# Four dense matmuls of ones ahead of six stages of a graph network on one core

### What does this kernel compute?

```python
h = relu(layernorm(x)); x = x + L0(h, src, dst)   # graph conv, then a top-2 mixture of 64 experts, batch norm
h = relu(layernorm(x)); x = x + L1(h, src, dst)   # mean of neighbours @ w_neigh, plus h @ w_self
h = relu(layernorm(x)); x = x + L2(h, src, dst)   # normalised graph conv, then a linear layer
h = relu(layernorm(x)); x = x + L3(h, ...)        # tensor product with edge attributes, linear layers at its end
...
def _moe_ff(x, Wg, bg, w1, b1, w2, b2):
    logits = x @ Wg + bg
    vals, idx = jax.lax.top_k(logits, TOP_K)
...
def _L3_gnn_ref(...):
...
    o0 = (z0a @ lin2_w00 + z0b @ lin2_w01) * a * inv2
    o1 = (jnp.einsum('nuc,uv->nvc', z1a, lin2_w10) + jnp.einsum('nuc,uv->nvc', z1b, lin2_w11)) * a[:, :, None] * inv2
```

### What was edited?

```diff
@@ table_stage
                     products(pe, cols(t), product[t % 2], beside[t % 2]).then_inc(s_product, 1)
+                hold_clock(pe, net, 4)
                 pe.wait_ge(s_w, 16 * loads)
                 if make_w:
```

### What did one profiled run look like?

How to read it: one execution, slowest core, us unless ns; L and a number is a source line. 1 busy time by engine, 2 the same in 40 slices (tenths; PEclk the granted TensorE clock), 3 DMA queues, 4 the chain that set the end, 5 groups by cost and what they waited for, 6 DMA issues and landing times. The chain is left out here.

```text
span 5585.6 us, 104178 instructions
## 1 busy us (share of the span) xinstructions
PE 4501.9 (81%) x22584; PEld 3548.1 (64%) x22584; DVE 3655.9 (65%) x11519; ACT 1963.4 (35%) x6147; POOL 3599.6 (64%) x3935
## 2 busy tenths in 40 slices
PE   4667777878899987777777877777666799999998
PEld 3545555557799975555555655554333788888887
DVE  7556666666311228455555556667777799999996
ACT  1322222222322225222222252221001777777774
POOL 0167777774566641777777747777776377777771
PEclk9888999996999999889999988888877899999998
DMA  6155555552799984555555546666554588888884
GB/s 188 59 141 150 148 151 150 151 153 71 272 338 336 337 272 108 143 150 148 151 151 151 153 118 202 201 203 186 161 163 130 152 259 260 260 258 260 259 257 94
DMA packets 688910, 1046.80 MB, mean 187 GB/s; under 512 B 210428, under 2 KB 532826, under 8 KB 687665
## 3 DMA queue, kind: packets, MB, share of 16 engines
q0 software_dynamic: 174048, 461.21, 29.9%
q1 hardware_dynamic: 270449, 411.16, 23.6%
q10 hardware_dynamic: 243904, 168.82, 9.8%
HBM read 809.10 MB, written 237.32 MB: 187 GB/s over the span
## 5 line engine op out<-in xcount | busy, mean ns | idle before, releaser
L856 POOL DMA_INDIRECT agg_msg<-table,src_c x2346 | 2223.6, 948 | 714.3 <-issue 689.6
L964 PE MATMUL bank<-agg_msg,agg_hot 128*125 x4992 | 1658.9, 445 | 737.8 <-SPq L1059 488.8
L964 PEld LDWEIGHTS bank<-agg_msg,agg_hot 128*125 128x125 f32 x4992 | 997.7, 215 | 1305.6 <-issue 1148.7
L882 DVE TENSOR_TENSOR acc<-acc,bank 125x256 f32 x2496 | 1048.8, 420 | 735.8 <-PE bank L964 712.7
L1984 POOL DMA_INDIRECT tp_src<-table,tp_idx x832 | 807.1, 970 | 295.6 <-issue 251.2
L1998 ACT ACTIVATE tp_hots<-tp_hot,tp_weight 128x125 f32<-128x125 f32 x2496 | 813.5, 390 | 276.7 <-PE bank L2015 237.4
L864 DVE TENSOR_SCALAR agg_hot<-iota_i,dst_p 128x126 f32<-128x126 f32 x2496 | 770.6, 310 | 53.6 <-PEq L1119 29.2
L2015 PEld LDWEIGHTS bank<-tp_msg,tp_hots 128*125 128x125 f32 x4992 | 680.5, 189 | 47.8
L2015 PE MATMUL bank<-tp_msg,tp_hots 128*125 128x128 f32 x4992 | 685.1, 274 | 0.0
L2049 DVE TENSOR_TENSOR acc<-acc,bank 125x512 f32 x832 | 632.0, 760 | 2.1 <-issue 1.3
L992 ACT ACTIVATE agg_made<-bank,agg_made 128x128 f32<-128x128 f32 x786 | 289.0, 368 | 846.3 <-PE bank L944 788.7
(11 more groups left out here) (359 smaller groups left out, 5393.0 us busy)
## 6 DMA issues: line engine op xcount, KB each, us to landing
tp_weight<-edge_rows SPq DMA_DIRECT2D x832, 130.0 KB
edge_rows<-agg_made ACTq DMA_DIRECT2D x262, 390.0 KB, 3.6
acc<-in_L_w_laid_dram SPq DMA_DIRECT2D x162, 512.0 KB
acc<-in_L_gnn_w_dram SPq DMA_DIRECT2D x162, 512.0 KB
kept_hots<-acc ACTq DMA_DIRECT2D x208, 252.0 KB
tp_hot<-kept_hots SPq DMA_DIRECT2D x208, 252.0 KB, 4.0
agg_msg<-table,src_c POOLq DMA_INDIRECT x2346, 3.0
table<-tab_out SPq DMA_DIRECT2D x40, 560.0 KB
```

What stands on the lines that cost most here:

```text
L856: pool.indirect_dma_start(out=msg[:, c % RING_C, 0:D], out_offset=None, in_=table[:, :], in_offset=bass.IndirectOffsetOnAxis(ap=net.src_c[ ...
L882: dve.tensor_tensor(row, row, bank[0:P, 0:D], ALU.add).then_inc(s_add, 1)
L964: pe.matmul(net.bank[w % BANKS][0:P, 0:sums], hot[w % HOTS][:, 0:P], node_row(msg, slots[w]), start=True, stop=True).then_inc(s_sum, 1)
```

### What were the times without the change?

| | |
|---|---|
| median of 3 runs | 5576.71 us (5556.56 to 5605.39) |
| the profiled execution's own time | 5587.22 us |
| its span | 5585.6 us |
| mean granted TensorE clock | 0.909 of full speed |
| busy TensorE | 4501.9 us, 81% |
| busy VectorE | 3655.9 us, 65% |
| busy GpSimd | 3599.6 us, 64% |
| busy ScalarE | 1963.4 us, 35% |
| DMA | 1046.80 MB, mean 187 GB/s |

### What happened to the run time?

Run time stayed within half a per cent, down by 0.45%.

| | before | after |
|---|---|---|
| median of 20 runs | 5588.62 us (5556.56 to 5605.39) | 5555.56 us (5548.39 to 5585.84) |
| profiled execution's own time | 5587.22 us | 5585.84 us |
| its span | 5585.6 us | 5584.2 us |
| mean granted clock in it | 0.909 | 0.914 |

The ratio is 0.9955, with a 95% interval of 0.9941 to 0.9968: the changed kernel is faster by 0.45%, about 25 us. Two things must be known to read this. The three first runs of the kernel before (5576.71 us in the middle) lay low in what it does; 20 runs have their median at 5588.62 us. And the times of the changed kernel fall into two groups, 13 at 5548 to 5557 us and 7 at 5577 to 5586 us, with nothing between. Its profiled execution is one of the upper group, so this trace doesn't show where most of the gain is.

A forecast was written before the change was run, and what follows sets the result against it. TensorE at the half clock was taken to bound the gate phase, with VectorE's work next. Gate phase 10, last stage 6 and table stages 4 make 20 us off 5576.71 us, less later starts: 5560 us, between 5534 and 5588 us.

The forecast's parts named there:

- The total: Whole kernel: 20 us off 5576.71 us, less the starts that come later, giving 5560 us.
- The limit: Gate phase: VectorE's work sets 1.08 us a tile against 1.56; at the full clock 50 tiles could save 24 us.
- A clock that falls again may stay down, so I count 10 us: Gate phase: at VectorE's pace TensorE has pauses, so 10 us counted of the possible 24 us.
- The last stage: Last stage: low clock for about the first 20 us; some 8 tiles at 0.8 us less save 6 us.
- 4 us from the table stages: Table stages: 2 us in the first, 4 us with two others like it, nothing for the one with a long wait.
- The path to a slower time: All six fronts: clock falls again in every gap, matmuls only delay the starts, runs land high in their spread: 5590 us.

### Why the prediction came out as it did

**The total was right.** The times of the changed kernel lie in two groups, 13 of 20 at 5548 to 5557 us and 7 at 5577 to 5586 us, so a gain is an average here. It was forecast that the change saves about 20 us and that the kernel takes 5560 us; measured are 5555.56 us and 0.45%, about 25 us (0.32 to 0.59%, or 18 to 33 us). That the time itself came within 5 us was in part luck. The forecast of 5560 us was counted down from a median of three runs that lay 12 us under the median of 20, and the median fell by 33 us against a mean effect of 25, since it jumps from the upper to the lower group. The base was 12 us too low and the change of the median 16 us larger than forecast, which nearly cancels.

**Main cause: the clock of the gate phase.** In the profile of the kernel before, its 50 tiles ran at the granted clock of 0.50 (1.2 GHz) to the end, with TensorE busy all the time. With the four dense matmuls ahead of it alone, the kernel took 5564.39 us at the median beside 5590.05 us (ratio 0.9961), all 12 runs at 5572 us or less, and in the trace the phase ran at 1.00 (2.4 GHz) and took 46.2 us from its first to its last turning in place of 73.9. Making TensorE start as late, but without the dense matmuls, left it at 0.50 and at 73.6 us, and all 12 runs lay at 5591 us or more. So it is the clock they raise, not the later start or the tiles in store. The Trainium skill, page "TensorE: Matmul & The Clock Gate", Part 1 on the clock gate, says that the throttled clock is the default and that activity releases it; the traces agree, 0.50 when the four matmuls begin and 1.00 from their end on. Without the four matmuls ahead of it the phase stayed at 0.50, though TensorE's records were busy for 20.00 of 20 us.

**The limit was read rightly, its size less so.** From VectorE's 13.85 us of work in 20 us a floor of 1.08 us a tile was forecast, and 24 us as the most to be had. At the full clock VectorE is busy for 19.48 of 20 us and the gain is 28 us: the floor is 0.95 us a tile (211 records, ten a tile, in 20 us), somewhat lower, as a record of VectorE now takes 0.17 us on average (19.48 us by 115) where it took 0.20 (13.85 by 70). Two of its operations became shorter, the update of the node rows (0.48 us in place of 0.63) and the marking of the chosen experts (0.29 in place of 0.38), while the others kept their length; why is open.

**"A clock that falls again may stay down, so I count 10 us": right in kind, and near in size by luck.** In the profiled execution of the changed kernel the clock rose, fell after about 7 us, after TensorE had waited twice for the experts' choice, and stayed down: 71.6 us, only 2 us won. No traced execution gained 10 us: it is all or nothing, 28 or 2 us. The kernel before already had the good case now and then: 25 of its 78 runs took 5577 us or less, against 21 of 32 with all six calls in the lower group. If those 25 are the same good case, which their mean clocks suggest and no trace shows, the average gain of the phase is, as an estimate, (21/32 - 25/78) x 28 = 9 us. That good case was no steady share of the kernel before, 4 of 20, 10 of 35 and 11 of 23 runs, so the estimate is rough.

**The last stage was mis-sized, 6 us for 9 and more.** It starts at the full clock, 50 records in 5 us in place of 27, and takes 64.0 us from first to last turning in place of 72.7. The dense matmuls fit into the wait for the weights. The forecast took 8 tiles at 0.8 us less each, with 1.4 us for a tile at the raised clock; but that price came from a stretch at a clock of 0.92 with slow tiles in it, and 64.0 us for 50 tiles are 1.3 us. It also took the low clock to last for 20 us each time, as in the one profile. In the four profiles of kernels without this call the stage took 71.5, 72.7, 79.3 and 81.4 us, the clock rising some 17 to 38 us after its first turning, and in the four with it 63.9 or 64.0 us. So the call is worth 8 to 17 us there, some 12 on average, and with the 9 us of the gate phase (estimates both, from few profiles) that makes 21 of the measured 25 us. With this call alone the median was 5579.46 us, 0.15% less by the ratio (its interval, 0.9966 to 1.0005, reaches 1, so the times alone don't show the gain; the profiles do).

**The step that failed: 4 us from the table stages.** With their four calls alone the ratio was 0.9998 (0.9977 to 1.0020): nothing. The first ran as thought, 27 records in place of 14 in 5 us at its front, and its turnings took 59.9 us, where five profiles without the call have 61.5 to 62.5; but the dense matmuls end after its first tile is ready, the turnings begin 1.5 us later, and the next stage comes no earlier. The second has 8 us without work behind the dense matmuls and is back at 0.50 when its first tile comes, which was forecast. In the third they stand ahead of the product of two weights that ScalarE waits for, which starts 6.1 us after the load is issued in place of 2.6, and the clock falls again within the first tiles. In the fourth TensorE waits 1.8 us for ScalarE behind them and the clock is up for a few microseconds only. The forecast had taken three of the four stages to have an empty front and to keep the clock that they are given; the front of the first is 1.5 us too short, the third has real work there, and the fourth loses the clock.

**The path to a slower time** (the clock falls in every gap and only the late starts remain, 5590 us) did occur in the gate phase of the upper group, at 5577 to 5589 us. It didn't come out slower than the kernel before, as the clock held in the last stage.

What stays open: why the clock of the gate phase holds in one execution and falls in the next. With the call ahead of the gate phase alone TensorE also waited twice for the choice (0.60 and 0.81 us, beside 0.55 and 0.59 us where it fell), and the clock held. In the two profiles with all six calls, both of the upper group, the stretch from the gate phase's last turning to the batch statistics behind the experts also took 729.4 and 729.7 us, in the six others 719.8 to 724.1; why isn't known. No execution of the lower group with all six calls has a trace; that it holds the full clock through the gate phase is inferred from the runs with fewer calls and from the mean clocks. The same page of the Trainium skill, Part 1, says that the monitor's window runs freely and doesn't restart with the kernel, which would make it a matter of chance where a pause falls; no run here tests that.

### What carries over to other kernels?

Look for a stage in which TensorE is busy all the time at the half clock: there the clock is the limit, and four dense matmuls in a wait at its front, which cost nothing there, can be worth a third of the stage. Four was the only number tried. Place them only where the front is empty for as long as they take (4 to 7 us here) and work follows at once; ahead of real work they delay it, and ahead of a long wait the clock is down again. With times in two groups a single profile, and a median of three, can show either, so look at the spread and the mean clock of all runs before explaining a trace.

### What was not expected of the hardware?

The same work is found at either clock: the gate phase ran at 0.50 for more than 70 us, with TensorE's records busy for 20.00 of 20 us, and at 1.00 through the same tiles, with 19.59 of 20 us busy, once four dense matmuls had raised the clock ahead of it. The last stage does the like with no change at all: with TensorE busy all the time, its clock rose 17 and 19 us after its first turning in two profiles of kernels without a call there, and 34 and 38 us after it in two others, so that the same stage took 71.5 to 81.4 us. And the kernel before spreads over 50 us for what looks like the same reason. Of 23 of its runs, those of 5563 to 5574 us had mean clocks of 0.909 to 0.915 and those of 5586 to 5614 us 0.903 to 0.908.
